# Self attention scores of a decoder layer: plain fp32 on 32 partitions a head in place of three rounded parts on 96

## The diff under test

q and k with their biases go unrounded into `qk_parts`, and one transfer spreads them over `QK`: group n of 32 partitions holds four heads, 16 rows of data each in every second partition, and a row for the maximum. `p1 n` and `p2 n` are now four fp32 products each on the 32 partitions of group n. The rounded parts, the doubled maxima and their steps on ScalarE, GpSimd and VectorE are gone. `w_hi` and `w_lo` get memory of their own. All engines' lists are ordered anew.

```diff
 ORDER = {
     "PE": """
-    x1c 1 @3, x2c 3 @4, x1c 2 @3, x2c 4 @4, v @1, mT @2, x2c 5 @4, x1c 3 @3, x1c 4 @3, x2c 6 @4, x1c 5 @3, x2c 7 @4,
-    xpv 0 @4, xpv 1 @4, p2 0 @2, p2 1 @2, qk 0 @1, qk 1 @1, p2 2 @2, p2 3 @2, qk 2 @1, qk 3 @1, pv 0 @2, pv 1 @2,
-    pv 2 @2, pv 3 @2, x1c 6 @3, x1c 7 @3, x1c 8 @3, norm @2, x1c 9 @3, x1c 10 @3, x2c 8 @4, x2c 9 @4, attnT @2,
-    x2c 10 @4, x1c 11 @3, x2c 11 @4, wo @2, x2c 12 @4, x1c 12 @3, x1c 13 @3, x2c 13 @4, x1c 14 @3, x2c 14 @4,
-    x1c 15 @3, x2c 15 @4, xqk @2, gT @6, xpv 2 @4, xpv 3 @4, xv @3, xmT @3, p1 0 @1, xnorm 0 @4, p1 1 @1, xnorm 1 @4,
-    x3T @5, p1 2 @1, p1 3 @1, logits @5, xattnT @4, x2c 0 @3, x2c 1 @3, y @4, xT @0, x2c 2 @3, x1c 0 @2
+    x2c 7 @5, x1c 5 @4, p2 0 @3, x1c 6 @4, qk 0 @2, x1c 7 @4, p2 1 @3, p2 2 @3, x1c 8 @4, xpv 1 @5, p2 3 @3,
+    x2c 8 @5, x1c 9 @4, x1c 10 @4, pv 0 @3, pv 1 @3, pv 2 @3, pv 3 @3, qk 1 @2, qk 2 @2, norm @3, qk 3 @2, x1c 11 @4,
+    x2c 9 @5, x2c 10 @5, v @2, attnT @3, x2c 11 @5, x1c 12 @4, wo @3, x1c 13 @4, x1c 14 @4, x2c 12 @5, xpv 2 @5,
+    x1c 15 @4, x2c 13 @5, gT @7, xqk @3, xv @4, x2c 14 @5, p1 0 @2, x2c 15 @5, p1 1 @2, x3T @6, xmT @4, xpv 3 @5,
+    xnorm 0 @5, xnorm 1 @5, p1 2 @2, p1 3 @2, xattnT @5, x2c 0 @4, x2c 1 @4, logits @6, xT @1, x1c 0 @3, x2c 2 @4,
+    mT @2, x2c 3 @4, x1c 1 @3, x1c 2 @3, x2c 4 @4, y @5, x2c 5 @4, x1c 3 @3, x1c 4 @3, x2c 6 @4, xpv 0 @4
     """,
...
-        qk_full = sb("qk_full", [P, 4, T])
-        qk_hi = sb("qk_hi", [P, 4, T])
-        qk_lo = sb("qk_lo", [P, 4, T])
-        Q3 = [sb(f"Q3_{i}", [P, 8, 2, T]) for i in range(2)]
-        K3 = [sb(f"K3_{i}", [P, 8, T]) for i in range(2)]
+        qk_parts = sb("qk_parts", [P, 4, T])
+        QK = [sb(f"QK{i}", [P, 4, 2, T]) for i in range(2)]
...
-        w_hi, w_lo = [[Q3[i][:, 2 * k:2 * k + 2].rearrange("p a b t -> p (a b) t") for i in range(2)] for k in range(2)]
+        w_hi, w_lo = [[sb(f"w_{k}{i}", [P, 4, P]) for i in range(2)] for k in ("hi", "lo")]
...
-                    for c, ks in enumerate((qk_hi, qk_lo, qk_hi)):
-                        sp.dma_start(K3[side][32 * c:32 * c + 32, :, :], ks[:, 2:4, :]).then_inc(k_placed, 16)
...
-                            sp.dma_start(Q3[side][r:r + 16, :, odd, :],
-                                         qs[64 * odd:64 * odd + 64, 0:2, :]).then_inc(q_placed, 16)
+                    sp.dma_start(QK[side][0:P:2], qk_parts[:]).then_inc(qk_placed, 16)
...
-                    sp.dma_start(Q3[side][96:98], max_rows[:]).then_inc(max_placed, 16)
+                    sp.dma_start(QK[side][31:P:32, :, 0, :], max_row[:]).then_inc(max_placed, 16)
...
-                    nc.gpsimd.tensor_tensor(qk_lo[:].bitcast(F32R), qk_full[:], qk_hi[:], ALU.subtract).then_inc(qk_lo_done, 1)
...
-                        pool.wait_ge(pv_in, B)
                         split(0, sides=(0,))
...
-                    nc.scalar.copy(qk_hi[:].bitcast(F32R), qk_full[:]).then_inc(qk_hi_done, 1)
...
-                        nc.vector.tensor_copy(max_twice[:].rearrange("p (a h) -> p a h", a=2),
-                                              negmax[:].unsqueeze(1).to_broadcast([P, 2, H])).then_inc(max_doubled, 1)
...
-                    nc.vector.scalar_tensor_tensor(out=max_rows[:].bitcast(F32R), in0=max_hi[:], scalar=is_lo,
-                                                   in1=Bk[0:2 * H, 0:T], op0=ALU.mult, op1=ALU.add).then_inc(max_rows_done, 1)
...
-                    for i in range(4):
-                        g, odd = 2 * n + i // 2, i % 2
-                        mm = pe.matmul(score_ring[bank_of[name, n, b]][:, i * T:(i + 1) * T], r(Q3[side][0:96, g, odd, :]),
-                                       r(K3[side][0:96, g, :]), start=True, stop=True)
+                    slot, at = bank_of[name, n, b], slice(32 * n, 32 * n + 31)
+                    for g in range(4):
+                        mm = pe.matmul(score_ring[slot][:, g * T:(g + 1) * T], QK[side][at, g, 0, :], QK[side][at, g, 1, :],
+                                       start=True, stop=True)
                     mm.then_inc(p1_in, 1)
...
-                    for i in range(2):
-                        g = 2 * n + i
-                        mm = pe.matmul(exp_ring[slot][:, i * 2 * T:(i + 1) * 2 * T], r(K3[side][:, g, :]),
-                                       r(Q3[side][:, g, :, :]), start=True, stop=True)
+                    slot, at = bank_of[name, n, b], slice(32 * n, 32 * n + 32)
+                    for g in range(4):
+                        mm = pe.matmul(exp_ring[slot][:, g * T:(g + 1) * T], QK[side][at, g, 1, :], QK[side][at, g, 0, :],
+                                       start=True, stop=True)
                     mm.then_inc(p2_in, 1)
```

More of the change, by code:

```diff
@@ L29 @@
+    xnorm 0 @5, xnorm 1 @5, p1 2 @2, p1 3 @2, xattnT @5, x2c 0 @4, x2c 1 @4, logits @6, xT @1, x1c 0 @3, x2c 2 @4,
+    mT @2, x2c 3 @4, x1c 1 @3, x1c 2 @3, x2c 4 @4, y @5, x2c 5 @4, x1c 3 @3, x1c 4 @3, x2c 6 @4, xpv 0 @4
     """,
     "DVE": """
-    mT @2, ln3s @5, x1c 3 @3, gates 7 @6, x1c 4 @3, gates 8 @6, gates 9 @6, gates 10 @6, x1c 5 @3, gates 11 @6,
-    gates 12 @6, ln3a @5, ln1s @0, gates 13 @6, gates 14 @6, gates 15 @6, qk @1, ln3b @5, x1c 6 @3, x1c 7 @3,
-    rsum @2, norm @2, x1c 8 @3, x1c 9 @3, attnT @2, x1c 10 @3, x1c 11 @3, ln1a @0, wo @2, ln2s @2, ln2a @2,
@@ L34 @@
-    x1c 12 @3, ln2b @2, x1c 13 @3, x1c 14 @3, ln1b @0, xqk @2, x1c 15 @3, xmT @3, xrsum 0 @4, xnorm 0 @4, p1 0 @1,
-    xrsum 1 @4, xnorm 1 @4, p1 1 @1, logits @5, p1 2 @1, gates 0 @5, gates 1 @5, p1 3 @1, gates 2 @5, gates 3 @5,
-    x1c 0 @2, y @4, x1c 1 @2, gates 4 @5, x1c 2 @2, gates 5 @5, gates 6 @5
+    gates 2 @7, x1c 2 @4, y @6, x1c 3 @4, x1c 4 @4, gates 3 @7, gates 4 @7, gates 5 @7, x1c 5 @4, x1c 6 @4,
+    gates 6 @7, gates 7 @7, gates 8 @7, gates 9 @7, gates 10 @7, gates 11 @7, x1c 7 @4, ln3s @6, gates 12 @7,
@@ L37 @@
+    gates 13 @7, gates 14 @7, gates 15 @7, x1c 8 @4, x1c 9 @4, x1c 10 @4, rsum @3, ln1a @1, norm @3, qk @2, attnT @3,
+    x1c 11 @4, x1c 12 @4, wo @3, ln2s @3, ln2a @3, x1c 13 @4, ln2b @3, x1c 14 @4, ln3a @6, x1c 15 @4, ln3b @6,
+    xqk @3, p1 0 @2, ln1s @0, xmT @4, xrsum 0 @5, xnorm 0 @5, xrsum 1 @5, xnorm 1 @5, p1 1 @2, ln1b @1, p1 2 @2,
+    p1 3 @2, logits @6, gates 0 @6, gates 1 @6, x1c 0 @3, x1c 1 @3
     """,
     "ACT": """
-    qk @1, pv @2, x2c 8 @4, x2c 9 @4, x2c 10 @4, x2c 11 @4, x2c 12 @4, x2c 13 @4, x2c 14 @4, x2c 15 @4, xqk @2,
@@ L40 @@
-    gT @6, xpv 3 @4, xv @3, xmT @3, x3T @5, xattnT @4, logits @5, x2c 0 @3, x2c 1 @3, xT @0, x2c 2 @3, x2c 3 @3,
-    x2c 4 @3, mT @1, x2c 5 @3, x2c 6 @3, x2c 7 @3, v @0, p2 0 @1, p2 1 @1, xpv 1 @3, p2 2 @1, p2 3 @1
+    x2c 12 @4, gT @6, x2c 13 @4, xqk @2, xv @3, x2c 14 @4, x2c 15 @4, x3T @5, xmT @3, xpv 3 @4, xattnT @4, x2c 0 @3,
+    x2c 1 @3, logits @5, x2c 2 @3, mT @1, x2c 3 @3, x2c 4 @3, x2c 5 @3, x2c 6 @3, xT @0, x2c 7 @3, p2 0 @1, p2 1 @1,
+    p2 2 @1, xpv 1 @3, p2 3 @1, pv @1, x2c 8 @3, x2c 9 @3, x2c 10 @3, v @0, x2c 11 @3
@@ L42 @@
     """,
     "Pool": """
-    root 1 @6, qk @1, root 2 @6, x_bo @2, root 3 @6, ln2a @2, ln1a @0, x3T @5, ln3a @4, root 0 @5
+    ln3a @5, ln1a @0, x3T @6, x_bo @1, root 0 @5, root 1 @5, root 2 @5, root 3 @5, ln2a @1
     """,
     "SP": """
-    xmax @3, xv @3, x_reset @2, gT @6, max @1, k_rows @0, q_rows @0, x_rows @1
+    max @3, rows @2, x_rows @3, xmax @4, x_reset @3, gT @7, xv @4
     """,
@@ L137, in decoder_layer @@
         br_sb = sb("br_sb", [P, E])
-        eye_sb = sb("eye_sb", [P, P + 2])
-        eye_m, is_lo, is_xlo = eye_sb[:, 0:P], eye_sb[0:32, P:P + 1], eye_sb[0:32, P + 1:P + 2]
+        eye_sb = sb("eye_sb", [P, P + 1])
+        eye_m, is_xlo = eye_sb[:, 0:P], eye_sb[0:32, P:P + 1]
         stats = [sb(f"stats{i}", [P, 6]) for i in range(3)]
@@ L148, in decoder_layer @@
         xnT = sb("xnT", [P, 2, T])
-        qk_full = sb("qk_full", [P, 4, T])
-        qk_hi = sb("qk_hi", [P, 4, T])
-        qk_lo = sb("qk_lo", [P, 4, T])
-        Q3 = [sb(f"Q3_{i}", [P, 8, 2, T]) for i in range(2)]
-        K3 = [sb(f"K3_{i}", [P, 8, T]) for i in range(2)]
+        qk_parts = sb("qk_parts", [P, 4, T])
+        QK = [sb(f"QK{i}", [P, 4, 2, T]) for i in range(2)]
         V1 = [sb(f"V1_{i}", [P, H, 32]) for i in range(2)]
         negmax = sb("negmax", [P, H])
-        max_twice = sb("max_twice", [P, 2 * H])
-        max_hi = sb("max_hi", [2 * H, T])
-        max_rows = sb("max_rows", [2 * H, T])
+        max_row = sb("max_row", [H, T])
         probs = sb("probs", [P, H, T])
@@ L213, in decoder_layer @@
         act1, act2 = [[xprobs[:, k, 2 * i:2 * i + 2, :].rearrange("p a t -> p (a t)") for i in range(4)] for k in range(2)]
-        act2_hi = [K3[i // 2][:, i % 2 * 4:i % 2 * 4 + 4, :].rearrange("p a t -> p (a t)") for i in range(4)]
+        act2_hi = [QK[i // 2][:, i % 2 * 2:i % 2 * 2 + 2].rearrange("p a b t -> p (a b t)") for i in range(4)]
         act2_lo = [XQK[i // 2][:, i % 2].rearrange("p a t -> p (a t)") for i in range(4)]
```

(84 more changed lines are left out.)

## What the kernel has to compute

```python
x = x + self_attn(layernorm(x), wq, bq, wk, bk, wv, bv, wo, bo)   # scores = q @ k.T * 256 ** -0.5; softmax(scores) @ v
x = x + cross_attn(layernorm(x), ctx, ...)                        # the same shape of work, 16 heads of 8 over 256 x 256
x = x + moe(layernorm(x))                                         # sum over experts of gate * square(relu(x @ w1.T)) @ w2.T
```

## The kernel as it stood

| | before |
|---|---|
| time, median of 3 | 982.18 us (975.3 to 982.5) |
| profiled execution: time / span | 973.75 us / 971.4 us |
| PE (TensorE matmul) busy | 887.3 us, 91% |
| DVE (VectorE) / ACT (ScalarE) / POOL (GpSimd) busy | 60% / 44% / 36% |
| chain of waits that ended last | PE 80%, DVE 7%, ACT 6%, issue 4%, DMA 2%, SP queue 1%, POOL 0% |
| granted TensorE clock, 200 to 300 us / 700 to 800 us | 0.83 / 1.00 |

### Profiler output for the unedited kernel

One profiled execution on the slowest core, in us unless ns is written; L12 is line 12 of the kernel. 1 busy time (PEld: TensorE's weight loads), 2 busy tenths in 40 slices (PEclk: granted clock), 3 DMA queues, 4 the chain that ended last, 5 costly groups with the idle time before them and its releaser, 6 DMA issues.

```text
span 971.4 us, 19152 instructions
## 1 busy us (share of the span) xinstructions
PE 887.3 (91%) x6400; PEld 700.8 (72%) x6400; DVE 579.4 (60%) x1376; ACT 423.2 (44%) x833; POOL 350.7 (36%) x512
## 2 busy tenths in 40 slices
PE   2677999999999999999998989999999999999997
PEld 1555666666666676766665568987989889999996
DVE  4256768777787767777666335545544555454554
ACT  1122545555555555555454524434344343444432
POOL 4010114324443244422433414544544333343341
PEclk8557978987789777887767699999999999999999
DMA  7112221122211221212202024333334454444342
GB/s 211 25 49 73 74 67 42 54 65 74 67 43 44 75 75 45 60 49 75 76 2 80 3 78 131 130 130 130 131 130 130 142 170 152 136 149 138 130 130 97
DMA packets 62226, 88.89 MB, mean 92 GB/s; under 512 B 7297, under 2 KB 42321, under 8 KB 62161
## 3 DMA queue, kind: packets, MB, share of 16 engines
q1 hardware_dynamic: 62128, 88.03, 29.6%
q0 software_dynamic: 32, 0.02, 0.0%
HBM read 59.23 MB, written 2.38 MB: 63 GB/s over the span
## 4 chain that ended last, share of the span: by engine, by line
PE 80%; DVE 7%; ACT 6%; issue 4%; DMA 2%; SPq 1%; POOL 0%; DVEq 0%; ACTq 0%; POOLq 0%
PE bank L1070 20%; PE bank L1058 19%; PE bank L916 8%; PE bank L1001 8%; ACT xprobs L536 4%; PE bank L971 3%; PE bank L886 3%; PE bank L930 3%; PE bank L907 2%; PE bank L897 2%; DVE xnegmax L732 2%; PE bank L937 2%; PE bank L977 2%; PE bank L1009 2%; PE bank L978 1%
## 5 line engine op out<-in xcount | busy, mean ns | idle before, releaser
L1070 PE MATMUL bank<-Q,K 128*128 128x256 f32 x1088 | 201.7, 283 | 4.8 <-DVE XQK L830 4.7
L807 DVE SCALAR_TENSOR_TENSOR xprobs<-bank,probs 128x512 f32<-128x512 f32 x136 | 93.8, 690 | 171.9 <-PE bank L1058 160.7
L1070 PEld LDWEIGHTS bank<-Q,K 128*128 128x128 f32 x1088 | 177.6, 191 | 18.5 <-issue 5.3
L536 ACT ACTIVATE xprobs<-bank 128x512 f32<-128x512 f32 x256 | 143.8, 596 | 80.7 <-PE bank L916 76.3
L732 DVE TENSOR_REDUCE xnegmax<-bank 128x2 f32<-128x512 f32 x256 | 167.8, 681 | 16.7 <-PE bank L907 15.8
L586 ACT ACTIVATE K<-xprobs 128x512 fp32r<-128x512 f32 x136 | 86.1, 633 | 204.5 <-DVE xprobs L807 204.4
L1070 PE MATMUL bank<-Q,XQK 128*128 128x256 f32 x544 | 153.9, 283 | 0.0
L1058 PE MATMUL bank<-x_hi,Q 128*128 128x512 f32 x544 | 149.7, 396 | 3.9 <-DVE logits L796 1.1
L916 PE MATMUL bank<-XQK 32*128 32x256 f32 x512 | 119.1, 382 | 14.6 <-ACT xprobs L536 12.7
L464 POOL CAST Q<-w_sb 128x256 fp32r<-128x256 f32 x136 | 54.6, 402 | 211.8 <-PE bank L1070 206.3
L916 PEld LDWEIGHTS bank<-XQK 32*128 32x128 f32 x512 | 81.2, 233 | 52.5 <-ACT xprobs L536 31.6
(11 more groups left out here) (127 smaller groups left out, 1116.3 us busy)
## 6 DMA issues: line engine op xcount, KB each, us to landing
probs<-gates_dram SPq DMA_DIRECT2D x68, 512.0 KB, 3.7
w_sb<-experts SPq DMA_DIRECT2D x68, 256.0 KB, 2.7
XQK<-xqk_parts SPq DMA_DIRECT2D x48, 256.0 KB, 2.5
K<-qk_hi SPq DMA_DIRECT2D x32, 128.0 KB, 3.6
Q<-qk_hi SPq DMA_DIRECT2D x64, 64.0 KB, 3.4
ctx<-ctx_in SPq DMA_DIRECT2D x16, 128.0 KB, 2.1
K<-qk_lo SPq DMA_DIRECT2D x16, 128.0 KB, 3.3
Q<-qk_lo SPq DMA_DIRECT2D x32, 64.0 KB, 2.7
```

The lines of the kernel that those rows point to most:

```text
L536: nc.scalar.activation(xprobs[:, :, n, :], exp_ring[slot][:].rearrange("p (k t) -> p k t", k=NX), ACT.Exp, scale=XSCALE).then_inc(x2c_done, 1)
L807: nc.vector.scalar_tensor_tensor(out=act1[u], in0=bank[4 + u][:], scalar=0.0, in1=groot[side][:, blk, :], op0=ALU.max, op1=ALU.mult).then_ ...
L1070: mm = pe.matmul(bank[tile // 2][:, (tile % 2) * D:(tile % 2 + 1) * D], r(a[u][:, t * P:(t + 1) * P]), r(w[side][:, 2:4, :]), start=False, ...
```

## On the chip

Change in run time: +4.3%.

| | before | after |
|---|---|---|
| time, median | 982.29 us (4 runs, 975.3 to 982.5) | 1019.69 us (4 runs, 1016.74 to 1023.38) |
| ratio, 95% interval | | 1.0433 [1.0389, 1.0476] |
| profiled execution: time / span | 973.75 / 971.4 us | 1018.27 / 1016.5 us |
| PE busy | 887.3 us, 91% | 938.2 us, 92% |
| DVE / ACT / POOL busy | 60% / 44% / 36% | 57% / 41% / 33% |

The change made the kernel slower, by 4.3% in the ratio; 965 us had been forecast. The kernel before, run again beside the experiments, has medians of 981.51 us (seven runs: six of 979.45 to 984.39 us and one of 939.3 us) and 980.66 us (13 runs, 973.07 to 983.11 us).

What follows compares the result with a forecast made beforehand. The prediction took TensorE to bound the attention stage. From 982 us it took 13 us for score products overlapping each other and cross pieces, and 5 us for other engines' dropped steps: 964, predicted as 965 us, range 935 to 1008 us.

Steps and rivals of the forecast that it cites:

- TensorE sets the pace: Attention stage, about the first 550 us: TensorE busy for 95.15 us of 100, so the change is priced there first.
- Two records a product, 16 products for each of the two scores: Both self-attention scores: 16 plain fp32 products of 128 columns a batch each; every product leaves two records, 0.262 us.
- The price of 0.131 us a record: TensorE, taken from the qk projection: 16.8 / 128 = 0.131 us a record, 0.262 us a product.
- Row groups run side by side: Score products on TensorE: four on one group take 1.05 us, groups overlap; five stretches make 5.2 us a batch.
- Six cross pieces covered by the scores: Cross attention: the 5.2 us of scores cover six pieces of about 0.37 us, leaving about 3.1 us added.
- The sum of both steps: Scores with covered cross pieces: about 3.1 us added where 3.9 stood, minus 0.8 us a batch, 13 us in 16.
- Gains off TensorE: Dropped ScalarE copy, GpSimd subtraction, VectorE second pass and eight of nine transfers: credited 0.3 us a batch, 5 us.
- The experts' buffers at nothing: Experts' own weight buffers: priced at nothing, since their first split waits for later work anyway.
- The way to the other side: New products overlap with nothing: 8.4 us a batch instead of 3.9, 72 us more, 1054 us; slower by over 1%: 0.26.

## Review

### Why the prediction was wrong

The forecast was 965 us, faster; the kernel took 1019.69 us, 37.4 us more than before. The main cause is that every score product in plain fp32 leaves two records on TensorE, of which those of one row group go in series and overlap only a little with the next group's. With those products and their operands in fp32r, one record each, and all else as changed, the kernel took 962.0 us, 57.7 us less than the changed kernel, at nearly the same clock. With the fp32 products kept and two row groups issued in turn it took 985.25 us, 34.4 us less, of which by an estimate 14 to 23 us came with a higher clock.

- **TensorE sets the pace: right.** It is 85% of the chain of waits after the change (80% before). Over the 15 batches (from the first to the last `wo`, attention's output projection) it is busy for 464.6 us in place of 421.8, at a mean granted clock of 0.81 in both.
- **Two records a product, 16 products for each of the two scores: right.** The trace has 32 records a batch for each. The price of 0.131 us a record was taken at a mixed clock; at full clock records of one group start 0.11 us apart.
- **"Row groups run side by side", five stretches of 1.05 us, 5.2 us a batch in all: this step failed.** The two scores took 7.4 us in a batch at full clock, 10.7 us in a slow one and 9.4 us on the mean of the 15. The step was read from fp32r cross pieces, where six products on three groups took 0.51 us; there each group has only two records at a time. The changed kernel issues eight records of one group, then eight of the next, and the second group began when five of the first had started: 1.71 us for two groups, where 1.05 had been counted. The second group's PSUM bank had been free for 3.57 us by then, so the bank was not what held it. Issued in turn the same records took 1.16 us. Busy time of the two scores within one batch:

| kernel | first + second scores, us | mean clock of the batch |
|---|---|---|
| before | 2.37 + 1.54 = 3.9 | 0.83 |
| changed, a batch at full clock | 3.42 + 3.99 = 7.4 | 1.00 |
| changed, a slow batch | 3.42 + 7.24 = 10.7 | 0.72 |
| changed, row groups in turn | 2.32 + 3.44 = 5.8 | 1.00 |
| changed, one record a product | 1.34 + 2.40 = 3.7 | 0.94 |
| changed, products over 128 rows | 4.27 + 4.37 = 8.6 | 1.00 |

- **Six cross pieces covered by the scores, minus 2.1 us a batch: right in kind, and too small.** Before, no score record lay beside a cross piece; after, 60.7 us of the 15 batches did, 4.0 us a batch. The sum of both steps still failed: scores and cross pieces together took 27.7 us more over the 15 batches, 1.8 us a batch, where 0.8 us less had been forecast.
- **The clock was left out.** A changed batch takes 28.5 us at full clock, but 37.1 us where the clock is at half for 20.5 us of it; in such a batch the second scores fell into the half clock and took 7.24 us. A batch before took 30.7 us at a mean clock of 0.83, and the one that ran near full clock (0.98) 27.1 us. The clock does not explain the slowdown: the mean of the stage is 0.81 before, after, and with one record a product. With the products over 128 rows it rose to 0.91, and the four runs still took 1000.39 to 1022.58 us.
- **Gains off TensorE, 5 us: not shown. The experts' buffers at nothing: right.** No run took the other engines' steps away alone. With one record a product the 15 batches took 440.4 us, 16.5 us less than before; scores and cross pieces together took 44.3 us less there, so that gain needs nothing from the other engines. The experts' stage took 405.7 us, and 407.1 us before.
- **The drain was not priced.** From the last `wo` to the first expert product it grew from 61.0 to 72.7 us. That goes with the engines' lists: 69.2 to 72.7 us in the four runs with the new lists and 32-row or old products, 61.0 and 63.2 us in the two with the old ones; with the products over 128 rows and the new lists it was 66.6 us. Neither order suits the other's products: the new products with the old lists took 1118.8 us, the old products with the new lists 1137.56 us, both at a mean clock of 0.69 over the 15 batches.
- **The way to the other side, 1054 us by products that overlap with nothing, came nearer to the mechanism.** It put the scores at 8.4 us a batch, and they took 9.4 on the mean. They did overlap, though, with cross pieces, for 4.0 us a batch, and the time stayed 34 us below it.

### What to carry to other kernels

Price a product by its records, and an overlap from rows of products of the same kind, in the same order of issue. Here one-record products on two row groups ran side by side even when they were issued group after group; two-record products did so fully only when the groups were taken in turn. What a group's busy time adds is not read from its row but from the union with what runs beside it. When a change of order also moves the clock, compare runs at a like clock before the gain is put down to the order. An order that was fitted to one set of steps is no neutral ground for another: crossing them here cost 99 us over the changed kernel and 155 us over the old one and told little of the change itself, whereas changing one property of the products told it at once.

### What the runs showed of the hardware that was not expected

- **Two-record products on two row groups.** 16 records took 1.71 us group after group and 1.16 us in turn, at full clock; 8 one-record products took 0.67 us group after group. The Trainium skill, page "TensorE: Matmul & The Clock Gate", section "Part 3: Packing small matmuls — row/col tiling", says that tiles on different row groups run concurrently and that matmuls stay in program order. The trace agrees with the first. With the second it agrees only in part: the group that stands behind starts late (0.56 us after the first one's start), but its first record, at 284.65 us, is ahead of the first group's last three, which start between 284.75 and 284.98 us.
- **TensorE can be busy throughout at half clock.** From 444.1 to 464.6 us of the changed kernel it was busy for 20.50 us of 20.50 at a granted clock of 0.50 (1.2 GHz). Ahead of the fall stood `p1` and cross pieces, on 31 or 32 rows, with a few transposes and the logits; `p2` and cross pieces on 32 rows filled most of the stretch, with `xpv` and `pv` (32 columns) and two pieces on 128 rows of 1.2 us each, and ahead of the rise stood the 128-row `qk` projection and transposes, from 461.2 us. What brought the clock down is not shown: other batches of the same kernel ran wholly at 1.00 (2.4 GHz), as batches did with the row groups in turn and with the products over 128 rows. The Trainium skill's page named above, in Part 1, "What's actually happening", writes: "the default state is throttled, and activity releases the throttle." In this stretch an engine with no gap in its records stayed at the lower level, and the measurement decides.
- **The same program can settle at another clock.** One run of the kernel before took 939.3 us at a mean clock of 0.932, the six others beside it 979.45 to 984.39 us at 0.864 to 0.870.
